# GpSimd takes over the two bf16 casts of the point weights from ScalarE

## The edit

Both casts of every group go from ScalarE's program into GpSimd's, each right ahead of the subtraction that uses it, with the same waits. ScalarE's calls in the offset stage and in sampling are removed. In GpSimd's program the order becomes cast, subtract (`first_residual`), cast, subtract (`second_residual`), at the places where the subtractions stood.

```diff
--- before.py
+++ after.py
@@ -643,12 +643,20 @@
 
             def first_residual(g):
 
+                pool.wait_ge(ccx_ready, g + 1)
+                if g == NG - 1:
+                    pool.wait_ge(tail_turned, turned_by(g - 2))
+                elif g >= 2:
+                    pool.wait_ge(parts_turned, g - 1)
+                nc.gpsimd.tensor_copy(part_rows(g, 0), ccx_rows(g)).then_inc(hi_done, 1)
                 pool.wait_ge(hi_done, g + 1)
                 pool.wait_ge(w63_ready, g + 1)
                 nc.gpsimd.tensor_tensor(ccx_rows(g), ccx_rows(g), part_rows(g, 0), ALU.subtract).then_inc(res_done, 1)
 
             def second_residual(g):
 
+                pool.wait_ge(res_done, g + 1)
+                nc.gpsimd.tensor_copy(part_rows(g, 1), ccx_rows(g)).then_inc(mid_done, 1)
                 pool.wait_ge(mid_done, g + 1)
                 nc.gpsimd.tensor_tensor(part_rows(g, 2), ccx_rows(g), part_rows(g, 1), ALU.subtract).then_inc(lo_done, 1)
 
@@ -892,19 +900,6 @@
             def exponent(g):
                 act.wait_ge(logit_ready, g + 1)
                 nc.scalar.activation(te[:], te[:], ACT.Exp).then_inc(exp_done, 1)
-
-            def first_part(g):
-
-                act.wait_ge(ccx_ready, g + 1)
-                if g == NG - 1:
-                    act.wait_ge(tail_turned, turned_by(g - 2))
-                elif g >= 2:
-                    act.wait_ge(parts_turned, g - 1)
-                nc.scalar.activation(part_rows(g, 0), ccx_rows(g), ACT.Copy).then_inc(hi_done, 1)
-
-            def second_part(g):
-                act.wait_ge(res_done, g + 1)
-                nc.scalar.activation(part_rows(g, 1), ccx_rows(g), ACT.Copy).then_inc(mid_done, 1)
 
             def keep_rows(g):
 
@@ -938,7 +933,7 @@
                     act.wait_ge(sel_ready, 1)
                 nth(t, S5, copy_tr3)
                 nth(t, S5 + 1, keep_v)
-                for tick, step in ((2, exponent), (12, keep_rows), (8, second_part), (6, first_part)):
+                for tick, step in ((2, exponent), (12, keep_rows)):
                     if group_at(t, tick) is not None:
                         step(group_at(t, tick))
                 if t == EDGE_TICK:
@@ -973,19 +968,12 @@
                 else:
                     nc.scalar.activation(rows[:, g, n, :], bank[5], ACT.Copy).then_inc(tail_kept, 1)
 
-            first_part(NG - 2)
             for k in range(PAIRS // 2):
                 relu(k)
                 if k == 0:
                     exponent(NG - 1)
                 if 1 <= k <= ROUNDS:
                     keep_round(k - 1)
-                if k == 2:
-                    second_part(NG - 2)
-                if k == 5:
-                    first_part(NG - 1)
-                if k == 7:
-                    second_part(NG - 1)
                 q, t = k // 8, 2 * k % TURN
                 if q and t == 6:
                     keep_attT(q - 1, 1)
```

## What the kernel has to compute

```python
off = (query @ w_off + b_off).reshape(B, L, H, P, 2)          # B 2, L 1024, H 16, P 4 here
attw = softmax((query @ w_attw + b_attw).reshape(B, L, H, P))
sx = clip(off[..., 0], 0, 1);  sy = clip(ref_y + off[..., 1], 0, 1)
ix = ((sx + 1) * L - 1) * 0.5;  iy = ((sy + 1) - 1) * 0.5
x0 = floor(ix);  fx = ix - x0                                  # linear interpolation of v at ix
wx0 = (1 - fx) * m0 * hy;  wx1 = fx * m1 * hy                  # hy from iy
sampled = v[x0] * wx0 + v[x0 + 1] * wx1
out = einsum('bhlpd,bhlp->blhd', sampled, attw) @ w_out + b_out
```

## Where the time went without the edit

| | before |
|---|---|
| time, median of 3 | 885.82 us |
| profiled execution, own time | 885.08 us |
| its span in the trace | 883.3 us |
| TensorE busy | 758.5 us (86%) |
| VectorE busy | 630.0 us (71%) |
| ScalarE busy | 465.1 us (53%) |
| GpSimd busy | 249.8 us (28%) |
| mean granted TensorE clock | 0.942 of full |

### One profiled run, no edit

How to read it: one execution, slowest core, us unless ns; L and a number is a source line. 1 busy time by engine, 2 the same in 40 slices (tenths; PEclk the granted TensorE clock), 3 DMA queues, 4 the chain that set the end, 5 groups by cost and what they waited for, 6 DMA issues and landing times.

```text
span 883.3 us, 10850 instructions
## 1 busy us (share of the span) xinstructions
PE 758.5 (86%) x3680; PEld 489.1 (55%) x3680; DVE 630.0 (71%) x1170; ACT 465.1 (53%) x818; POOL 249.8 (28%) x198
## 2 busy tenths in 40 slices
PE   4999999789999989966999987999979991029998
PEld 3777777568766667723445453444434440018887
DVE  3467688876678658874799977578659997993333
ACT  2444444555433767765555531433369967944341
POOL 3000000456786102246567731000014320000000
PEclk9999999889999999969999997999999996559999
DMA  8900000032043300000000000000004339701111
GB/s 269 348 7 1 1 1 1 0 92 41 5 137 92 49 1 1 1 0 1 1 1 1 1 1 0 1 0 1 1 40 159 157 143 374 267 0 36 48 47 60
DMA packets 31787, 52.82 MB, mean 60 GB/s; under 512 B 3187, under 2 KB 26995, under 8 KB 30582
## 3 DMA queue, kind: packets, MB, share of 16 engines
q1 hardware_dynamic: 30192, 50.62, 17.4%
q10 hardware_dynamic: 1542, 1.52, 0.6%
HBM read 35.28 MB, written 16.84 MB: 59 GB/s over the span
## 4 chain that ended last, share of the span: by engine, by line
PE 68%; ACT 13%; DVE 10%; issue 5%; DMA 2%; POOL 1%; ACTq 1%; SPq 0%; DVEq 0%; POOLq 0%
PE pair L1496 10%; PE pair L1543 9%; PE pair L1140 7%; PE pair L1144 4%; PE pair L1424 4%; PE pair L1392 4%; PE pair L1407 3%; PE pair L1186 3%; DVE wide L2002 3%; PE pair L1249 3%; PE pair L1293 2%; PE pair L1435 2%; ACT upq L1069 2%; ACT g2q L1075 2%; PE pair L1289 2%
## 5 line engine op out<-in xcount | busy, mean ns | idle before, releaser
L1849 DVE SCALAR_TENSOR_TENSOR hat<-pair,hat 128x1024 f32<-128x1024 f32 x64 | 77.9, 1218 | 31.4 <-ACT hat L958 19.9
L958 ACT ACTIVATE hat<-pair 128x1024 f32<-128x1024 f32 x64 | 65.5, 1024 | 61.5 <-PE pair L1392 61.5
L1521 PE MATMUL pair<-xqs,wuT 128*128 128x512 f32 x192 | 84.7, 601 | 4.8 <-ACT up_stage L1025 4.8
L1496 PE MATMUL pair<-xqs,wgT 128*128 128x512 f32 x192 | 85.7, 604 | 0.0
L1543 PE MATMUL pair<-wdT,hid 128*128 128x256 f32 x384 | 83.1, 379 | 0.4 <-DVE hid L2050 0.4
L712 POOL TENSOR_TENSOR hat<-hat 128x1024 f32<-128x1024 f32 x30 | 70.7, 2358 | 41.2 <-DVE hat L1849 41.2
L1543 PEld LDWEIGHTS pair<-wdT,hid 128*128 128x128 f32 x384 | 72.9, 190 | 11.1 <-DVE hid L2050 1.2
L1521 PEld LDWEIGHTS pair<-xqs,wuT 128*128 128x128 f32 x192 | 36.9, 194 | 51.3 <-issue 51.0
L612 POOL TENSOR_TENSOR rstd<-lnt,half 128x8 f32<-128x8 f32 (+2 forms) x15 | 26.3, 1756 | 133.7 <-DVE lnt L1587 133.7
L1140 PE MATMUL pair<-wT,ft_sb 128*128 128x256 f32 x256 | 63.8, 392 | 0.0
L1090 ACT ACTIVATE hid<-wide,unit 128x768 f32<-128x768 f32 x32 | 32.5, 1026 | 57.2 <-DVE hid L2050 43.7
(11 more groups left out here) (230 smaller groups left out, 1742.3 us busy)
## 6 DMA issues: line engine op xcount, KB each, us to landing
up_far<-up_stage SPq DMA_DIRECT2D x24, 512.0 KB, 2.6
ups<-up_far SPq DMA_DIRECT2D x8, 1536.0 KB, 7.0
x_sb<-in_x_dram SPq DMA_DIRECT2D x8, 512.0 KB, 7.4
c_sb<-in_ctx_dram SPq DMA_DIRECT2D x8, 512.0 KB, 8.4
ctx<-in_ctx_dram SPq DMA_DIRECT2D x32, 128.0 KB
out_dram<-x_sb SPq DMA_DIRECT2D x16, 256.0 KB, 2.1
ctx<-in_ctx_dram SPq DMA_DIRECT2D x16, 126.0 KB
four<-in_c_four_dram SPq DMA_DIRECT2D x1, 1280.0 KB, 9.3
```

The source lines that it names most:

```text
L958: nc.scalar.activation(ramp(n), sides_of(n)[:].rearrange("p i t -> p (i t)"), ACT.Relu).then_inc(relu_done, 1)
L1496: last = mm(bank[2 + oc][:], wgT[:, c, oc * 128:(oc + 1) * 128], xqs[:, s, c, :], start=(c == 0), stop=(c == DC - 1))
L1521: last = mm(bank[2 + oc], wuT[:, c, oc * 128:(oc + 1) * 128], xqs[:, t % 2, c, :], start=(c == 0), stop=(c == DC - 1))
L1849: V.scalar_tensor_tensor(ramp(n), sides_of(n)[:].rearrange("p i t -> p (i t)"), 0.0, ramp(n), ALU.max, ALU.add).then_inc(hat_done, 1)
```

## Expected

TensorE was taken to bound the offset stage. 1.7 us at the seam and 0.5 us in the first quad sum to 2.2 us; with 1 us for the clock, 3 us in all: 885.8 to 882.8 us, range 878.5 to 886.5.

## Timing with the edit

New time over old: 0.9971, so close to no change.

The kernel after takes 882.06 us (median of 22 runs, 879.98 to 884.29), the kernel before in the same session 883.9 us (median of 22). The ratio is 0.9971, 95% interval 0.9957 to 0.9985: 0.29% faster, 2.6 us (1.3 to 3.8). The two medians lie 1.8 us apart; the ratio compares the fast runs, without one of the kernel before that took 961.7 us. The profiled execution took 882.36 us, its span 880.6 us.

What follows compares the result with a forecast made beforehand.

Steps and rivals of the forecast that it cites:

- The groups whose turns lie in the offset stage bring nothing: Offset stage, groups 0 to 5: the change gives slack to slack, since TensorE's chain of waits does not run over the casts.
- At the seam the first late turn moves by 1.7 us: Seam to sampling: TensorE's first late turn moves from 380.8 to about 379.1 us, then bound by the copy of rows.
- ScalarE's cast ahead of attT: First quad of sampling: ScalarE loses the cast at 401.70 us, before attT on the chain, worth 0.5 us.
- GpSimd's cast takes 0.6 us: Seam: estimate for GpSimd's cast of 512 elements, from 1.192 us for 1,024; the parts end by 373.5 us.
- With most of the pause ahead of the first late turn gone, the clock may fall later or not at all: After the seam: full clock would shorten turns, sides and edge products by about 3 us; chance a third, adding 1 us.
- VectorE held back by GpSimd would cost up to 7 us: Six groups: 12 casts each holding VectorE back 0.6 us would, if reaching TensorE, add 7 us, about 891 us; thought unlikely.
- sum of 2.2 us: Seam and first quad of sampling: 1.7 us from the earlier turn plus 0.5 us from the cast before attT.
- clock bonus of 1 us: Stretch after the seam: 1 us added to the forecast gain for a one-third chance of about 3 us at full clock.

## Review

### Why the prediction was right on the time and missed on the clock

The prediction was 882.8 us, 3.0 us under the 885.8 us that the kernel before was known to take (median of 3). Measured were 882.06 us against 883.9 us for the kernel before in the same session, ratio 0.9971: 2.6 us (1.3 to 3.8). The predicted range, 878.5 to 886.5 us, also held the outcome that nothing changes.

The main cause, as far as the runs show it, is the seam from the offset stage (projections and point weights) to sampling (ramps and takes). The weights of group 5 are split into their bf16 parts before TensorE asks for them, so that the first turn of such parts within sampling (the first late turn, below) starts 6.5 us after the last turn of the offset stage in place of 8.3 us. Together with the casts that ScalarE no longer makes within sampling this is worth about 1.8 us: 1.0 us for group 5 up to the first `take` (the product of the ramps with the values), 0.8 us for the rest up to the output projection. This sum is an estimate from the traces of three kernels whose TensorE clock was held up with extra matmuls in its gaps, so it is shown there and carried over to the plain kernel by argument. In plain kernels no part of the change by itself gained: with the casts of group 5 alone on GpSimd the ratio was 1.0016 (0.9998 to 1.0033), with those of groups 6 and 7 alone 0.9999 (0.9982 to 1.0016), with those of groups 0 to 4 alone 1.0000 (0.9977 to 1.0024). How much of the 2.6 us is the seam and how much is where the clock fell stays open.

Step by step:

- **The groups whose turns lie in the offset stage bring nothing.** Right. With the casts of groups 0 to 4 alone moved the kernel took 883.94 us, ratio 1.0000, which by its interval leaves 2 us either way; but the turns of the offset stage stayed 9.67 us apart, so nothing moved there.
- **At the seam the first late turn moves by 1.7 us, to where the copy of rows ends.** The copy is ScalarE's, of the rows turned last in the offset stage. Right at the turn: 1.83 us, and it then waited for that copy. But a turn is not the end of the chain. ScalarE's two ramps (the relu of what TensorE makes of the turned rows) come next, and they start little earlier, so that at full clock only 1.0 us of it is left at the second turn; moving ScalarE's first cast of the next group away as well gives 0.45 us back. The prediction did not follow the chain one step past the turn.
- **ScalarE's cast ahead of attT (the copy of finished sums that TensorE's edge products wait for) gives 0.5 us.** About right: in the trace before, those products waited for attT and started 0.68 us after the product before them, and 0.32 us after it, without a wait, once the cast was gone. This cast and ScalarE's casts of group 6 together were 0.8 us between two kernels that both held the clock.
- **GpSimd's cast takes 0.6 us.** It took 0.61 to 0.80 us, at no cost, as the group is ready seven microseconds early. The Trainium skill, page "GPSIMD Engine Reference", section "Engine selection", says that GpSimd is roughly at line rate with one input and about half as fast as VectorE with two; the trace agrees in kind: GpSimd's cast of 128x512 took 0.61 us where ScalarE's took 0.65, and its subtraction of the same size 1.15 us, where VectorE's two-input `ab<-qq,pair` of 128x512 takes 0.69 us.
- **With most of the pause ahead of the first late turn gone, the clock may fall later or not at all (a chance of a third, worth 3 us).** This is the step that missed. In the profiled execution after the change the clock fell the same 7.9 us after the last turn as before, though TensorE's pause was 0.6 us in place of 2.4 us. It came back sooner (after 10 us in place of 14) and fell once more, onto a take and two edge products, which the prediction had not thought of. In the profiled pair 1.5 us of the 2.1 us gained by the first take were gone again at the output projection. In the two kernels that made only group 5 ready earlier the clock did fall later, 10.7 and 11.0 us after the last turn, and then again three times and once, and neither gained. So the pause alone does not settle it. With extra matmuls in the gaps the clock stayed at 1.00 over the same stretch, and the kernel before then came to its first take after 18.6 us in place of 20.6, so that the clock is worth 2.0 us up to there; 3 us was somewhat high. The Trainium skill, page "TensorE: Matmul & The Clock Gate", section "HAM oscillation — how this bites in real kernels", describes such a repeated fall in kernels whose TensorE waits for DMA between short bursts of matmuls. The trace agrees in the repetition, with two stretches at 0.50 here, but not in the waits: these are of 1.4 us at most, well under those described there.
- **VectorE held back by GpSimd would cost up to 7 us.** It was held back and no cost shows: VectorE was busy 2.7 us more (its product `te<-off,ts` took 1.02 us in the median in place of 0.43, while its tensor_scalar on `ty` went from 0.88 to 0.28 us), and moving the ten casts of groups 0 to 4 alone left the turns 9.67 us apart and the ratio at 1.0000. The Trainium skill, page "SBUF — State Buffer", section "Who interferes with whom", has VectorE and GpSimd share a port pair that one of them holds for a whole instruction; the lengthened VectorE instructions agree with that.

So the time landed near the forecast with a sum of 2.2 us that is 1.8 us at a held clock, and with a clock bonus of 1 us that no run confirmed as such. That the two add up to 3 us beside a measured 2.6 us is in part luck. What the clock does to changes of this size is shown by the two kernels that did half of it: with the casts of group 5 alone on GpSimd, and with ScalarE making them earlier, the first late turn was as early as after the whole change (6.5 and 6.7 us after the last turn), and the times were 886.09 and 887.49 us against 883.57 us before, with takes of 1.92 us at half clock in place of 1.07 us. Over whole executions the clock and the time go together: of 87 executions of the kernel before, 43 had a mean granted clock of 0.946 and took 883.2 us on average, 14 had 0.948 and took 881.4 us, 7 had 0.938 and took 888.1 us. After the change the seven at 0.946 took 881.5 us on average, 1.7 us less than before at the same clock, which fits the 1.8 us, though they ran in another session. The same comparison gives the parts of the change nothing: with group 5 alone on GpSimd five executions at 0.942 took 886.4 us against 886.1 us for eight of the kernel before, and with groups 6 and 7 alone eight at 0.946 took 883.6 us against 883.2 us. Why the parts bring nothing and the whole brings 1.7 us is open; a mean clock does not tell onto which work the half-clock stretches fall. Why one order of work meets the half-clock stretches more often than another stays open too. In the traces the orders do differ: the three kernels whose first late turn came after 8.3 us (before, and with the casts of groups 0 to 4 or of groups 6 and 7 alone moved) had one stretch at 0.50 there, of about 13.7 us; the three where it came after 6.5 to 6.7 us had one of about 10.3 us and then one to three shorter ones.

### What to carry to other kernels

An idle engine is the right place for a step that another engine makes late only because of its place in the order, and the gain is read from the one consumer that is waiting for it, here one turn of eight groups; moving the step up on the same engine makes it ready as well (a first late turn after 6.7 us in place of 8.3). Follow the chain at least one full round past that consumer: 1.8 us at the turn was 1.0 us one round later. Where TensorE works in short bursts, a gain of one or two microseconds can be paid back in full and more by where the clock falls (1.8 us gained and 4.5 us lost with group 5 alone), so compare such changes with the clock held up, or over many executions, and do not take the difference of two profiled spans for it: 1.7 of the 2.7 us between the spans here lay ahead of everything that the change touches.

### What the runs showed of the hardware

- The granted clock fell to 0.50 in a stretch where TensorE after the change never paused for more than 1.4 us and was busy 3.08 of the 6 us around the fall (376 to 382 us, the part at half clock counted in). With extra matmuls in the gaps it was busy 5.02 of 6 us there and the clock stayed at 1.00; but near 400 us two of the five kernels with such a fill fell to 0.50 all the same.
- The same kernel meets different clocks from execution to execution: 0.935 to 0.948 in the mean for the kernel before, and the time goes with it, from 880.3 to 892.8 us. The Trainium skill, page "TensorE: Matmul & The Clock Gate", section "What's actually happening", says that the point of change varies from run to run, since the monitor does not start with the kernel; the spread seen here agrees.
- Extra matmuls in the gaps, four in each and three in the first, shortened the kernel after the change by 1.9 us in its span (median 878.4 us in place of 880.3) but hardly in its time (ratio 0.9970 in place of 0.9971; the two were measured in different sessions): the part of the time that lies outside the span grew from 1.8 to 2.5 us. What it consists of stays open.
- With the casts on GpSimd one VectorE product of 128x256 (`te<-off,ts`) went from 0.43 to 1.02 us in the median, while a tensor_scalar of the same size (on `ty`) went from 0.88 to 0.28 us. VectorE's busy time as a whole grew by 2.7 us.
